# The first feed-forward block's normalise-and-transpose stage moves into the previous tile

## The edit

The feed-forward function is split in two. `ffn_prestage` holds the scaling, the transposes, the copies to xnT and the carry; `ffn_main` holds the rest, beginning with the fillers. The prestage of the next tile's first block is emitted after this tile's attention and ahead of this tile's second block, and has buffers of its own, xst2 and xnT2, and PC in place of PT as a transpose target. The first tile's prestage is emitted ahead of the loop. The second block's prestage keeps its place; its 200 fillers now stand behind its transposes. To make room for the two buffers y2 goes, so that attention and second block write y1 in place, and VectorE waits for the store of y1 at the start of the next tile's first block. Two buffers of the setup (brqb, wstage) become views of S1 and xkT.

```diff
     y1 = A("y1", [128, 2, D], F32)
-    y2 = A("y2", [128, 2, D], F32)
     xst = A("xst", [128, 2, D], F32)
+    xst2 = A("xst2", [128, 2, D], F32)
+    xnT2 = A("xnT2", [128, DC, TT + 1], BF16)
     xnT = A("xnT", [128, DC, TT + 1], BF16)
...
-    def ffn_sublayer(src, dst, cidx, prefetched=False, filler=0):
-        pe_filler(filler)
-        B.barrier("vector", CT)
+    def ffn_prestage(src, stbuf, xnTbuf, cidx, b0, b1, prefetched=False,
+                     reset_carry=False):
         if prefetched:
             nmu, rst = PF_NMU, PF_RST
         else:
             ln_stats(src, with_ln2=False, sum_ready=True)
             nmu, rst = C_NMU, C_RST
         for s_i in range(2):
-            B.v(lambda v, s_i=s_i, nmu=nmu, rst=rst: v.tensor_scalar(
-                out=xst[:, s_i, :], in0=src[:, s_i, :],
-                scalar1=nmu[:, s_i:s_i + 1], scalar2=rst[:, s_i:s_i + 1],
-                op0=ALU.add, op1=ALU.mult), sync=False)
-        e_cc = B.v(lambda v, c=carry[cidx]: v.tensor_copy(
-            out=xnT[:, :, 0:1].rearrange("p c o -> p (c o)"), in_=c[:]),
+            B.v(lambda v, s_i=s_i, nmu=nmu, rst=rst, src=src, stbuf=stbuf:
+                v.tensor_scalar(
+                    out=stbuf[:, s_i, :], in0=src[:, s_i, :],
+                    scalar1=nmu[:, s_i:s_i + 1], scalar2=rst[:, s_i:s_i + 1],
+                    op0=ALU.add, op1=ALU.mult), sync=False)
+        if reset_carry:
+            B.v(lambda v, c=carry[cidx]: v.memset(c[:], 0.0))
+        e_cc = B.v(lambda v, c=carry[cidx], xnTbuf=xnTbuf: v.tensor_copy(
+            out=xnTbuf[:, :, 0:1].rearrange("p c o -> p (c o)"), in_=c[:]),
             sync=False)
         B.barrier("tensor", CV, CS)
         for cc in range(8):
-            e_t0 = B.t(lambda t, cc=cc: t.transpose(
-                out=PT32[:, cc * 128:(cc + 1) * 128],
-                in_=xst[:, 0, cc * 128:(cc + 1) * 128], identity=idf[:]),
+            e_t0 = B.t(lambda t, cc=cc, b0=b0, stbuf=stbuf: t.transpose(
+                out=b0[:, cc * 128:(cc + 1) * 128],
+                in_=stbuf[:, 0, cc * 128:(cc + 1) * 128], identity=idf[:]),
                 ev=(cc == 7))
         for cc in range(8):
-            e_t1 = B.t(lambda t, cc=cc: t.transpose(
-                out=PA[:, cc * 128:(cc + 1) * 128],
-                in_=xst[:, 1, cc * 128:(cc + 1) * 128], identity=idf[:]),
+            e_t1 = B.t(lambda t, cc=cc, b1=b1, stbuf=stbuf: t.transpose(
+                out=b1[:, cc * 128:(cc + 1) * 128],
+                in_=stbuf[:, 1, cc * 128:(cc + 1) * 128], identity=idf[:]),
                 ev=(cc == 7))
         B.wait("scalar", CT, e_t0)
         B.wait("scalar", CV, e_cc)
         B.barrier("scalar", CV)
-        e_e0 = B.s(lambda s_: s_.copy(
-            out=xnT[:, :, 1:129],
-            in_=PT32[:].rearrange("p (c j) -> p c j", c=8)), sync=False)
+        e_e0 = B.s(lambda s_, b0=b0, xnTbuf=xnTbuf: s_.copy(
+            out=xnTbuf[:, :, 1:129],
+            in_=b0[:].rearrange("p (c j) -> p c j", c=8)), sync=False)
         B.wait("scalar", CT, e_t1)
-        e_e1 = B.s(lambda s_: s_.copy(
-            out=xnT[:, :, 129:257],
-            in_=PA[:].rearrange("p (c j) -> p c j", c=8)), sync=False)
+        e_e1 = B.s(lambda s_, b1=b1, xnTbuf=xnTbuf: s_.copy(
+            out=xnTbuf[:, :, 129:257],
+            in_=b1[:].rearrange("p (c j) -> p c j", c=8)), sync=False)
         B.wait("vector", CS, e_e1)
-        B.v(lambda v, c=carry[cidx]: v.tensor_copy(
-            out=c[:], in_=xnT[:, :, 256:257].rearrange("p c o -> p (c o)")),
+        B.v(lambda v, c=carry[cidx], xnTbuf=xnTbuf: v.tensor_copy(
+            out=c[:], in_=xnTbuf[:, :, 256:257].rearrange("p c o -> p (c o)")),
             sync=False)
-        B.v(lambda v: v.tensor_sub(
+        state["pre" + str(cidx)] = (e_e0, e_e1)
+
+    def ffn_main(src, dst, stbuf, xnTbuf, cidx, filler=0):
+        pe_filler(filler)
+        B.barrier("vector", CT)
+        e_e0, e_e1 = state["pre" + str(cidx)]
+        B.wait("vector", CS, e_e1)
+        B.wait("vector", CS, e_e0)
+        B.v(lambda v, xnTbuf=xnTbuf: v.tensor_sub(
             out=S1[:].rearrange("p (c j) -> p c j", c=8),
-            in0=xnT[:, :, 1:257], in1=xnT[:, :, 0:256]))
+            in0=xnTbuf[:, :, 1:257], in1=xnTbuf[:, :, 0:256]))
         for cc in range(8):
-            B.v(lambda v, cc=cc: v.scalar_tensor_tensor(
+            B.v(lambda v, cc=cc, xnTbuf=xnTbuf: v.scalar_tensor_tensor(
                 out=xrT[:, cc, :], in0=S1[:, cc * 256:(cc + 1) * 256],
-                scalar=murk[:, cc, 0:1], in1=xnT[:, cc, 0:256],
+                scalar=murk[:, cc, 0:1], in1=xnTbuf[:, cc, 0:256],
                 op0=ALU.mult, op1=ALU.add), sync=False)
-            e_mx = B.v(lambda v, cc=cc: v.scalar_tensor_tensor(
+            e_mx = B.v(lambda v, cc=cc, xnTbuf=xnTbuf: v.scalar_tensor_tensor(
                 out=xkT[:, cc, :], in0=S1[:, cc * 256:(cc + 1) * 256],
-                scalar=murk[:, cc, 1:2], in1=xnT[:, cc, 0:256],
+                scalar=murk[:, cc, 1:2], in1=xnTbuf[:, cc, 0:256],
                 op0=ALU.mult, op1=ALU.add), sync=False)
         B.wait("tensor", CV, e_mx)
...
 
-        evs = ffn_sublayer(xb, y1, 0, prefetched=True, filler=40)
+        B.wait("vector", B.SO, state["out_dma"])
+        evs = ffn_main(xb, y1, xst2, xnT2, 0, filler=40)
         state["x_free"] = evs[-1]
         if nxt is not None:
             load_x(*nxt)
...
             B.wait("vector", B.SO, state["out_dma"])
             e = B.v(lambda v, b=b, po=po: v.scalar_tensor_tensor(
-                out=y2[:, b, :], in0=po[:], scalar=C_RD[:, b:b + 1],
+                out=y1[:, b, :], in0=po[:], scalar=C_RD[:, b:b + 1],
                 in1=y1[:, b, :], op0=ALU.mult, op1=ALU.add,
                 accum_out=C_SUM[:, b:b + 1]), sync=False)
             e_at.append(e)
         B.wait("vector", CV, e_at[-1])
 
-        evs = ffn_sublayer(y2, y2, 1, filler=200)
+        if nxt is not None:
+            ffn_prestage(xb, xst2, xnT2, 0, PC, PA, prefetched=True,
+                         reset_carry=(nxt[1] == 0))
+        ffn_prestage(y1, xst, xnT, 1, PT32, PA)
+        evs = ffn_main(y1, y1, xst, xnT, 1, filler=200)
 
         B.wait("sync", CV, evs[-1])
         B.wait("sync", B.SO, B.SO.n)
         state["out_dma"] = B.dma(
             "sync", B.SO,
             Y[seq, t0:t0 + TT, :].rearrange("(s p) d -> p s d", p=128),
-            y2[:])
+            y1[:])
 
     tiles = [(seq, ti) for seq in range(NSEQ) for ti in range(NT)]
     for idx, (seq, ti) in enumerate(tiles):
         if ti == 0:
             B.barrier("vector", CT)
-            B.v(lambda v, c=carry[0]: v.memset(c[:], 0.0), sync=False)
             B.v(lambda v, c=carry[1]: v.memset(c[:], 0.0))
         if idx == 0:
             load_x(seq, ti)
             prefetch_stats()
+            ffn_prestage(xb, xst2, xnT2, 0, PC, PA, prefetched=True,
+                         reset_carry=True)
         nxt = tiles[idx + 1] if idx + 1 < len(tiles) else None
         emit_tile(seq, ti, nxt)
```

More of the change, by code:

```diff
@@ L158, in build_program @@
     onesb = A("onesb", [128, 1], BF16)
-    brqb = A("brqb", [1, D], BF16)
     onerow = A("onerow", [1, 128], BF16)
-    wstage = A("wstage", [128, 1024], BF16)
     stats = A("stats", [128, 64], F32)
@@ L228, in build_program @@
     wstage2 = xrT[:].rearrange("p c j -> p (c j)")
+    wstage = xkT[:].rearrange("p c j -> p (c j)")[:, 0:1024]
     tp_done = {}
@@ L373, in build_program @@
                                       in1=S2[0:1, 1024:2048], op=ALU.add))
-        e_bb = B.v(lambda v: v.tensor_copy(out=brqb[:], in_=S2[0:1, 0:1024]))
+        e_bb = B.v(lambda v: v.tensor_copy(
+            out=S1[:].bitcast(BF16)[0:1, 0:1024], in_=S2[0:1, 0:1024]))
         B.wait("tensor", CV, e_bb)
         B.barrier("tensor", CV, CS)
+        brow_b = S1[:].bitcast(BF16)
         B.t(lambda t: t.matmul(out=PB[:, 0:512], lhsT=onerow[:],
-                               rhs=brqb[0:1, 0:512], start=True, stop=True))
+                               rhs=brow_b[0:1, 0:512], start=True, stop=True))
         e_bm = B.t(lambda t: t.matmul(out=PB[:, 512:1024], lhsT=onerow[:],
-                                      rhs=brqb[0:1, 512:1024], start=True,
+                                      rhs=brow_b[0:1, 512:1024], start=True,
                                       stop=True), ev=True)
@@ L543, in ffn_sublayer @@
             B.wait("scalar", CT, e_rm[s_i])
-            e_rv = B.s(lambda s_, s_i=s_i, ps=ps: s_.activation(
-                out=xst[:, s_i, :], in_=ps[:], func=AF.Tanh, scale=0.5),
+            e_rv = B.s(lambda s_, s_i=s_i, ps=ps, stbuf=stbuf: s_.activation(
+                out=stbuf[:, s_i, :], in_=ps[:], func=AF.Tanh, scale=0.5),
                 sync=False)
         B.wait("vector", CS, e_rv)
-        e_r5 = B.v(lambda v: v.tensor_scalar(
-            out=xst[:].rearrange("p s d -> p (s d)"),
-            in0=xst[:].rearrange("p s d -> p (s d)"),
```

(9 more changed lines are left out.)

## What the kernel has to compute

```python
x = x + 0.5 * ffn(layernorm(x))
x = x + attn(layernorm(x))
x = x + 0.5 * ffn(layernorm(x))

def ffn(x):                     # x_prev: x one token earlier, zero before the first
    xr = mu_r * x + (1 - mu_r) * x_prev
    xk = mu_k * x + (1 - mu_k) * x_prev
    return sigmoid(xr @ W_r.T) * (square(relu(xk @ W_k.T)) @ W_v.T)

def attn(x):
    xn = layer_norm(x) * g + b
    q, k, v = split(xn @ qkv_w + qkv_b)
    k = elu(k * sigmoid(xn @ gate_w + gate_b)) + 1
    q = elu(q) + 1
    return (tril(q @ k.T) @ v) / (sum(q * cumsum(k), -1) + eps)
```

## The kernel as it stood

| what | value |
|---|---|
| time, median of 2 runs | 3434.74 us (3428.94 to 3440.53) |
| profiled execution, its own time | 3446.81 us |
| its span (slowest of 8 cores) | 3445.2 us |
| TensorE matmuls busy | 1911.6 us (55%) |
| TensorE weight loads busy | 1288.3 us (37%) |
| VectorE busy | 1381.3 us (40%) |
| ScalarE busy | 513.3 us (15%) |
| mean granted TensorE clock, slowest core | 0.748 of full speed |
| chain that ended last | TensorE 47%, VectorE 30%, issue 9%, ScalarE 7%, DMA 6% |

### One profiled run, no edit

The page is one execution under the profiler, slowest core; times in us unless marked ns, Lnnn a source line. Parts: engine busy times, 40 slices in busy tenths (PEclk is TensorE's granted clock), DMA queues, the critical chain, the costliest instruction groups (busy, mean ns, idle before and its releaser), DMA issues.

```text
span 3445.2 us, 32694 instructions; the slowest of 8 cores (3394.3 to 3445.2 us)
## 1 busy us (share of the span) xinstructions
PE 1911.6 (55%) x9724; PEld 1288.3 (37%) x15004; DVE 1381.3 (40%) x2931; ACT 513.3 (15%) x573; POOL 19.8 (1%) x36
## 2 busy tenths in 40 slices
PE   3626464556646556565656456464646646556565
PEld 2113333333333434334344333334333333434334
DVE  2233444353443334344343534444343443334343
ACT  2001111111111111111111111111111111111111
POOL 0000000000000000000000000000000000000000
PEclk9857776777767777777777767677777867778777
DMA  6612020120212011020201212120211212011020
GB/s 209 232 38 86 11 102 10 49 74 37 86 37 86 1 60 63 37 86 2 100 23 40 83 37 86 37 86 1 74 49 37 86 37 86 1 58 66 37 74 13
DMA packets 40923, 207.82 MB, mean 60 GB/s; under 512 B 3736, under 2 KB 3896, under 8 KB 23360
## 3 DMA queue, kind: packets, MB, share of 16 engines
q1 hardware_dynamic: 35008, 180.55, 14.8%
q0 software_dynamic: 5760, 25.18, 2.0%
HBM read 180.54 MB, written 25.18 MB: 60 GB/s over the span
## 4 chain that ended last, share of the span: by engine, by line
PE 47%; DVE 30%; issue 9%; ACT 7%; DMA 6%; DVEq 1%; ACTq 0%; SPq 0%; POOLq 0%
PE PB L512 5%; PE PB L558 5%; PE PC L666 4%; PE PA L523 3%; PE PT L523 3%; PE PT L666 3%; PE PC L512 3%; DVE S L423 3%; PE PC L558 3%; DVE xrT L497 3%; PE PC L781 3%; DVE xkT L501 3%; DMA wstr<-qstream 3%; PE PA L666 2%; DVE S L493 2%
## 5 line engine op out<-in xcount | busy, mean ns | idle before, releaser
L512 PE MATMUL PB<-xkT,wT 128*128 128x256 bf16 x1024 | 180.1, 359 | 336.0 <-DVE xkT L501 336.0
L548 DVE TENSOR_SCALAR xst<-xst 128x2048 f32<-128x2048 f32 x32 | 39.3, 1227 | 666.3 <-ACT xst L544 666.3
L470 PE MATMUL PT<-idf,xst 128*128 128x128 f32 x256 | 59.2, 408 | 397.3 <-DVE xnT L465 397.3
L512 PEld LDWEIGHTS PB<-xkT,wT 128*128 128x128 bf16 x1024 | 128.5, 128 | 390.7 <-issue 347.2
L558 PE MATMUL PB<-wT,xrT 128*128 128x512 bf16 x512 | 173.5, 514 | 127.3 <-ACT xst L544 127.3
L450 PEld LDWEIGHTS <-wT 128*128 128x128 bf16 x5280 | 232.7, 100 | 8.0 <-issue 3.7
L666 PE MATMUL PC<-wstr,xn2T 128*128 128x512 bf16 x512 | 158.2, 478 | 52.6 <-DMA wstr<-qstream 29.9
L482 ACT CAST xnT<-PT 128x1024 bf16<-128x1024 f32 x32 | 32.6, 1020 | 902.9 <-PE PT L470 902.9
L666 PE MATMUL PA<-wstr,xn2T 128*128 128x512 bf16 x512 | 133.2, 420 | 42.2 <-ACT xn2T L629 21.7
L781 PE MATMUL PC<-xkT,KT 128*128 128x256 bf16 (+1 forms) x1152 | 142.7, 270 | 16.9 <-DVE Vb L683 16.9
L558 PEld LDWEIGHTS PB<-wT,xrT 128*128 128x128 bf16 x512 | 61.9, 125 | 240.0 <-issue 221.5
(11 more groups left out here) (153 smaller groups left out, 2851.7 us busy)
## 6 DMA issues: line engine op xcount, KB each, us to landing
wstr<-qstream SPq DMA_DIRECT2D x128, 1024.0 KB, 4.9
xb<-x POOLq DMA_DIRECT2D x16, 1024.0 KB, 5.4
y<-y SPq DMA_DIRECT2D x16, 1024.0 KB, 4.9
qstream<-Vb POOLq DMA_DIRECT2D x8, 1024.0 KB, 5.0
S<-qkv_w SPq DMA_DIRECT2D x6, 1024.0 KB, 10.3
S<-W_r SPq DMA_DIRECT2D x4, 1024.0 KB, 6.4
S<-W_k SPq DMA_DIRECT2D x4, 1024.0 KB, 6.6
S<-W_v SPq DMA_DIRECT2D x4, 1024.0 KB, 5.8
```

The source lines that it names most:

```text
L470: e_t0 = B.t(lambda t, cc=cc: t.transpose(out=PT32[:, cc * 128:(cc + 1) * 128], in_=xst[:, 0, cc * 128:(cc + 1) * 128], identity=idf[:]), ...
L512: e = B.t(lambda t, jc=jc, cc=cc, ps=ps, col=col: t.matmul(out=ps[:, col:col + 256], lhsT=wT[:, cc, D + jc * 128:D + (jc + 1) * 128], rhs= ...
L548: e_r5 = B.v(lambda v: v.tensor_scalar(out=xst[:].rearrange("p s d -> p (s d)"), in0=xst[:].rearrange("p s d -> p (s d)"), scalar1=0.5, sc ...
```

## Forecast, written ahead of the run

Neither engine was taken to work at capacity: VectorE, TensorE and ScalarE hand one tile to each other. Per boundary 6.8 - 1.7 = 5.1 us lost, over 15 boundaries 77 us (2.2%), gave 3512 us, range 3478 to 3540.

## On the chip

New time over old: 1.0306, so slower.

| | before | after |
|---|---|---|
| time, median | 3443.11 us (10 runs) | 3546.43 us (11 runs) |
| ratio, after to before | | 1.0306, 95% interval 1.0282 to 1.033 |
| span of the profiled execution, slowest core | 3445.2 us | 3537.6 us |
| TensorE matmuls / VectorE / ScalarE busy | 1911.6 / 1381.3 / 513.3 us | 1921.2 / 1383.8 / 513.2 us |

The change made the kernel 3.1% slower, 103 us, outside the range that was given. VectorE and ScalarE do the same work in both; what changed is how long they wait.

The account below looks back on a forecast made before the run.

Parts of the forecast that it names:

- the stage would not be hidden in its new place: Between attention and the second block's statistics, VectorE would wait for the copies: 6.8 us come back there each tile.
- what the boundary gives: At the tile boundary, 6.8 us of stage leave but VectorE waits for y1's store: difference 1.7 us earlier.
- the fillers would not warm the clock: Behind the second block's transposes, 200 fillers take 9.2 us, fit TensorE's 10.5 us wait, and leave the clock unwarmed.
- The rival of the prediction: Fillers hold the clock up for second-block W_k matmuls: up to 31 us saved, 3481 us; within 2%, chance 0.35.

## Looking back

### Why the prediction was right in direction and wrong in size

**The main cause.** The change takes a stage of 6.6 us from the tile boundary, where it was on the path, and puts it between attention and the second block, where it is on the path as well. By itself that is a draw: the stage costs 103.4 us more in its new place, and with the store's wait out of the way the boundary gives 99.7 us (99.2 us before, -0.5 then). What makes the kernel slower is that output and attention result now share one buffer, and VectorE waits for that buffer's store at the start of the next tile, where the stage that would have covered the store has just been removed. With this wait alone moved to the first write into the buffer, the kernel took 3445.22 us instead of 3546.43: the wait costs 101 us. What is left is 0.3% over the kernel before, which took about 3437 us when timed anew beside this run. With the stage alone put back to the boundary and the wait left, it took 3447.21 us: behind the stage the store is nearly free. The loss needs both.

**That the stage would not be hidden in its new place: right.** The prediction said that VectorE can't start the second block's statistics until the copies have ended, and put 6.8 us on that, 102 us for 15 boundaries; the stretch grew by 103.4. The trace shows VectorE idle for 5.11 us there, with the statistics next in its order and their data ready. With the carry taken after the statistics, and the statistics no longer made to wait for the copies, so that VectorE need not stand, the stretch fell by 77.0 us, and the kernel took 3463.28 us. So most of the cost is in the order of the instructions and in what they wait for, not in the work. The Trainium skill, "TensorE: Matmul & The Clock Gate", section "Architectural detail: the array is 16× 32×32, not 1× 128×128", says that VectorE's queue is a strict FIFO. The 5.11 us fit that but don't test it, since in the changed kernel the statistics themselves were written to wait for all that ScalarE had been given, the copies among it.

**The term that was mis-sized: what the boundary gives.** The prediction counted 1.7 us a boundary, 25 us in all, by setting the store's 4.9 us against the stage that it replaces. The boundary gave 14.7 us, and the first block behind it took 16.0 us more, so nothing was left. Two things were off, and a third lies outside the sum:

- The boundary itself was 84.5 us instead of the forecast 74. The forecast took one boundary of one core, and the store's time to landing, for all. In one tile on the slowest core the difference started 5.16 us after the store's issue, not 4.9; VectorE's idle time until the store averages 5.33 us there (79.9/15), the boundary 5.6 us over all cores, and on two of the cores 6.4 us. Before, the boundary averaged 6.6 us (99.2/15), not 6.8.
- The sum held no term for the first block's matmuls. Those that follow a wait ran longer at the low clock: in one tile the first half of the W_v matmuls took 6.22 us at a mean granted clock of 0.57, and 5.30 us at 0.68 with the store's wait moved away. Moving the wait gave back 85.0 us at the boundary and 19.4 us in the first block.
- The forecast time was counted from 3434.74 us, the median of two runs; over ten runs the kernel before took 3443.11. Of the 34 us between the forecast 3512 and the measured 3546.43, 8 are this and 26 are the change's size, 103 us instead of 77.

The forecast of 77 us becomes the measured one with these: 103.4 ahead of the second block, -14.7 at the boundary, +16.0 in the first block and +5.9 in the other stretches are 110.6 us on the average core of the traces; the medians differ by 103.

**That the fillers would not warm the clock: right.** The rival of the prediction had the 200 weight loads behind the transposes hold the clock up and save 1.9 us in each second block. In one tile the granted clock was 0.50 while they ran and in the first 5 us of the matmuls behind them. In all 128 second blocks of the trace (16 tiles, 8 cores) it stood at half when the W_k matmuls began, and it rose 4.3 us later on average, 4.0 before the change. The second block took 658.4 us against 654.9.

**What stays open.** The lower clock in the first block goes with when it starts, but why isn't settled. That TensorE has no transposes at the boundary is not the reason: with 16 of them put back, writing what nothing reads, the kernel took 3546.11 us and the first block 672.0. The 0.3% by which the two repaired kernels (the wait moved, or the stage put back) stay behind the one before is traced in part only. Some of it stands in the second block (657.9 and 659.7 us against 654.9), where from the first W_k matmul on the clock was at half for 9.7 us a tile in both, against 8.7 before. The place of the fillers alone doesn't make this: with VectorE spared the standing they stood in the same place, and the second block took 651.9 us.

Nor is it known whether the move can pay. The two repairs that leave the stage in its new place weren't run together; if the 77.0 us of the one came off the 3445.22 us of the other, the kernel would take about 3370 us, an estimate from these two runs.

### What to carry to other kernels

Moving a serial stage along the same path saves nothing unless the engine that waits for it has other work next in its order: split it at the wait, and put independent work between issue and use. Before taking a stage away, ask which transfer or wait it has been covering, above all if the same change makes two buffers one. And place a wait for a buffer at the first write into it, not at the start of the function that will write it: here that line alone was 101 us.

### What the hardware showed that was not expected

The same first block, with the same instructions, took about 40.6 us a tile when its difference started 0.1 us before or about 7 us after the previous tile's end, and about 42.2 us when it started 5.3 us after it. The clock's records show where the time went. Averaged over 15 tiles and 8 cores, in the changed kernel the clock stood at half when a first block's W_k matmuls began and rose 5.2 us later; from there to the block's end it was at half for 11.5 us. With the wait for the store moved these were 4.0 and 7.5 us, before the change 4.1 and 7.4, and with 16 transposes put back into the boundary 5.4 and 12.2. This wasn't a matter of one core: in the changed kernel two cores waited about 7 us for the store in most tiles (its median time to landing was 6.2 and 6.1 us there, 4.9 on the slowest core), and in such tiles their first block took 40.5 us, while six cores waited 5.3 to 5.4 us and took 42.2. On those two cores boundary and first block together (751 and 752 us) came to no more than on the other six (752 to 755), though they waited 15 us longer for the store. So a wait's length alone didn't tell its cost: some of it was given back, or added to, by the clock that the matmuls behind it got.

The Trainium skill, "TensorE: Matmul & The Clock Gate", section "What's actually happening", says that the activity which releases the clock is watched in windows that run freely and don't start anew with a kernel, so that the point at which the clock rises depends on where the work falls in them. That would fit a rise that came 5.2 us after the first W_k matmul in one kernel and 4.0 in another, but no run here moved this alone, and it isn't shown to be the reason.
